# Attention denominators from running totals on GpSimd and DMA, and the values of two key tiles in one tiled stretch

### Which function is being tuned?

```python
def _L0_xattn_ref(x, cross_input, ...):
    att = jnp.einsum('bhqd,bhkd->bhqk', q, k) * scale
    att = jnp.where(causal[None, None], att, -jnp.inf)
    y = jnp.einsum('bhqk,bhkd->bhqd', jax.nn.softmax(att, axis=-1), v)
    attc = jnp.einsum('bhqd,bhkd->bhqk', qc, kc) * scale
    y = y + jnp.einsum('bhqk,bhkd->bhqd', jax.nn.softmax(attc, axis=-1), vc)
```

### What was edited?

The denominators come from running totals. Each step has a role: "p" and "d" open a total (the exponentials are written straight into it), "P" is added to its total by GpSimd, "D" by a DMA that accumulates from SBUF to SBUF and that GpSimd issues, and "N" is its own term. A group has 9 terms in place of 17, all terms of a sum in one slot, 22 additions on GpSimd (self-attention's diagonal tiles only in their valid columns) and 7 accumulating DMAs of up to 1 MB. The denominator has no PSUM bank of its own: it takes one of the 3 score banks in turn, and the maxima have 4 banks in place of 3. `weigh` of an even key tile is put off by a slot, so that two key tiles stand together. Terms, reciprocals and scalings that fall beyond a group's 38 slots run in the slots of the next group, and the loop over groups has 38 slots.

```diff
-        RING = 3
+        RING, SCORES = 4, 3
         ps_max = ctx.enter_context(nc.psum_tensor("ps_max", [P, RING, BANK], F32))
-        ps_score = ctx.enter_context(nc.psum_tensor("ps_score", [P, RING, BANK], F32))
+        ps_score = ctx.enter_context(nc.psum_tensor("ps_score", [P, SCORES, BANK], F32))
         ps_y = ctx.enter_context(nc.psum_tensor("ps_y", [P, BANK], F32))
-        ps_den = ctx.enter_context(nc.psum_tensor("ps_den", [P, BANK], F32))
...
-        PROBS, ADD_SLOTS = 8, 2
+        PROBS = 7
         prob = sb("prob", [P, PROBS, HG, BANK], F32)
-        prob_sum = sb("prob_sum", [P, ADD_SLOTS, HG, BANK], F32)
+        pool_sum, dma_sum = ([sb(f"{n}{a}", [P, HG, BANK], F32) for a in range(2)] for n in ("pool_sum", "dma_sum"))
...
-        def whole(s):
-            c, a, kt, *_ = steps[s]
-            return keys(a, kt) == P and not (a == SELF and kt * P >= c * BANK)
+        weigh_slot = [s + (1 if steps[s][2] % 2 or s in last_step else 2) for s in range(STEPS)]
+        PLAN = {(0, CROSS): "pdPPDPPDPNDPP", (0, SELF): "pPPP",
+                (1, CROSS): "pdPPDPPDPNDPP", (1, SELF): "pdPPDPPP"}
+        role = [PLAN[c, a][kt] for c, a, kt, *_ in steps]
+        sums = {"p": pool_sum, "P": pool_sum, "d": dma_sum, "D": dma_sum}
+        pool_adds = [s for s in range(STEPS) if role[s] == "P"]
+        dma_adds = [[s for s in range(STEPS) if role[s] == "D" and sum_of[s] % 2 == a] for a in range(2)]
+        in_ring = [s for s in range(STEPS) if role[s] not in "pd"]
+        def opening(s):
+            return max(i for i in range(s + 1) if role[i] == role[s].lower())
+        def home(s):
+            if role[s] in "pd":
+                return sums[role[s]][sum_of[s] % 2]
+            return prob[:, in_ring.index(s) % PROBS]
         terms = []
         for n in range(SUMS):
-            s = min(i for i in range(STEPS) if sum_of[i] == n)
-            while s <= last_step[n]:
-                of = [s]
-                while whole(s) and len(of) < TERM_STEPS and of[-1] < last_step[n] and whole(of[-1] + 1):
-                    of.append(of[-1] + 1)
-                slot = of[-1] + (ADD_DELAY if len(of) > 1 else 1)
+            of_sum = [s for s in range(STEPS) if sum_of[s] == n]
+            latest = min([i for i in range(STEPS) if sum_of[i] == n + 2] + [STEPS + i for i in range(STEPS) if sum_of[i] == n + 2 - SUMS]) - 1
+            found = [(weigh_slot[s], (s,)) for s in of_sum if role[s] == "N"]
+            for letters, delay in (("pP", 3), ("dD", 4)):
+                of = tuple(s for s in of_sum if role[s] in letters)
+                if of:
+                    found.append((min(latest, weigh_slot[of[-1]] + (delay if len(of) > 1 else 0)), of))
+            found = [(max(slot for slot, _ in found), of) for _, of in found]
+            for slot, of in sorted(found):
                 if terms:
                     before, slot_before = terms[-1]
                     slot = max(slot, slot_before + (sum_of[before[0]] != n))
-                terms.append((tuple(of), slot))
-                s += len(of)
+                terms.append((of, slot))
         TERMS = len(terms)
-        added = [i for i in range(TERMS) if len(terms[i][0]) > 1]
-        adds = [(i, s) for i in added for s in terms[i][0][1:]]
-        ADDS = len(adds)
...
-        REC_SLOT, SCALE_SLOT = 2, 6
-        rec_in_slot = {}
-        for n in range(SUMS):
-            rec_in_slot.setdefault(min(den_slot[n] + REC_SLOT, SLOTS), []).append(n)
+        term_slot = [slot for _, slot in terms]
+        den_slot = [term_slot[i] for i in last_term]
+        add_slot = [s + 0 * (role[s] == "D") for s in range(STEPS)]
+        copy_slot = [weigh_slot[last_step[n]] for n in range(SUMS)]
+        rec_slot = [den_slot[n] + 2 for n in range(SUMS)]
+        scale_slot = [den_slot[n] + 6 for n in range(SUMS)]
+        SLOTS = STEPS
+        LATE = max(scale_slot) + 1 - STEPS
+        def due(slots, s, g, late):
+            left = [(i, g - 1) for i, slot in enumerate(slots) if slot == s + STEPS and not (isinstance(g, int) and g == 0)]
+            return left + [(i, g) for i, slot in enumerate(slots) if slot == s and not late]
+        def item(s, h):
+            return s * HG + h + sum(slot % STEPS < s for slot in den_slot)
+        def den_item(n):
+            return (den_slot[n] % STEPS + 1) * HG + sum(slot % STEPS < den_slot[n] % STEPS for slot in den_slot)
+        ITEMS = STEPS * HG + SUMS
+        at = {item(s, h): (s, h) for s in range(STEPS) for h in range(HG)} | {den_item(n): n for n in range(SUMS)}
+        assert len(at) == ITEMS
...
-        slot_cost = [(BANK - steps[s][3] if s < STEPS else BANK) + 400 for s in range(SLOTS)]
-        slot_cost[0], slot_cost[1] = 0, slot_cost[1] // 2
+        slot_cost = [BANK - steps[s][3] + 800 + 0 for s in range(SLOTS)]
...
         block = ctx.enter_context(nc.Block())
+        def wait_bank(pe, g, i):
+            m, back = user_before(i, ITEMS, SCORES), 0
+            if m < 0:
+                if isinstance(g, int) and g == 0:
+                    return
+                m, back = m + ITEMS, 1
+            if isinstance(at[m], tuple):
+                s, h = at[m]
+                pe.wait_ge(prob_ready, (g - back) * PROB_COUNT + (s * HG + h + 1))
+            elif not (isinstance(g, int) and g - back - den_slot[at[m]] // STEPS < 0):
+                pe.wait_ge(den_copied, (g - back - den_slot[at[m]] // STEPS) * SUMS + (at[m] + 1))
...
@@ -921,21 +960,26 @@
                 for p in range(2):
                     pool.memset(ks[a][p][HL:HL + 1, :, :], SHIFT).then_inc(shift_set, 1)
-            def add(g, j):
-                i, s = adds[j]
-                q, first_step = added.index(i), terms[i][0][0]
+            def add(g, s):
+                c, a, kt, f, *_ = steps[s]
+                k, total = keys(a, kt), sums[role[s]][sum_of[s] % 2]
                 pool.wait_ge(prob_ready, g * PROB_COUNT + (s + 1) * HG)
-                total = prob_sum[:, q % ADD_SLOTS]
-                if s == first_step + 1:
-                    so_far = prob[:, first_step % PROBS]
-                    if not (isinstance(g, int) and g == 0 and q < ADD_SLOTS):
-                        m = user_before(q, len(added), ADD_SLOTS)
-                        pool.wait_ge(den_done, g * TERMS + (added[m] + 1 - (TERMS if m < 0 else 0)))
+                if role[s] == "P":
+                    j = pool_adds.index(s)
+                    pool.wait_ge(pv_done, g * STEPS + (opening(s) + 1))
+                    if not (isinstance(g, int) and g == 0 and j == 0):
+                        pool.wait_ge(pool_added, g * len(pool_adds) + j)
+                    pool.tensor_tensor(total[0:k, :, f:BANK], total[0:k, :, f:BANK], home(s)[0:k, :, f:BANK], ALU.add)\
+                        .then_inc(pool_added, 1)
                 else:
-                    so_far = total
-                    pool.wait_ge(prob_added, g * ADDS + j)
-                pool.tensor_tensor(total, so_far, prob[:, s % PROBS], ALU.add).then_inc(prob_added, 1)
+                    j, adds = dma_adds[a].index(s), len(dma_adds[a])
+                    pool.wait_ge(pv_done, g * STEPS + (opening(s) + 1))
+                    if not (isinstance(g, int) and g == 0 and j == 0):
+                        pool.wait_ge(dma_added[a], g * (16 * adds) + 16 * j)
+                    pool.sem_inc(dma_begun, 1)
+                    pool.dma_start(total[0:k, :, f:BANK], home(s)[0:k, :, f:BANK], accum_op=ALU.add)\
+                        .then_inc(dma_added[a], 16)
...
                     pe.wait_ge(shift_loaded[c][a], g * 16 + 16)
-                n = s * HG + h
-                if not (isinstance(g, int) and g == 0 and n < RING):
-                    pe.wait_ge(prob_ready, g * PROB_COUNT + (user_before(n, PROB_COUNT, RING) + 1))
-                last = pe.matmul(ps_score[0:k, n % RING, f:BANK], ks[a][p][0:HL + 1, h, kt * P:kt * P + k],
+                n = item(s, h)
+                wait_bank(pe, g, n)
+                last = pe.matmul(ps_score[0:k, n % SCORES, f:BANK], ks[a][p][0:HL + 1, h, kt * P:kt * P + k],
                                  qs[a][p][0:HL + 1, c, h, f:BANK], start=True, stop=True)
                 if a == SELF and kt * P >= c * BANK:
-                    last = pe.matmul(ps_score[0:k, n % RING, f:f + P], const.ident_bf[:, :], const.mask_kq[:, :],
+                    last = pe.matmul(ps_score[0:k, n % SCORES, f:f + P], const.ident_bf[:, :], const.mask_kq[:, :],
                                      start=False, stop=True, skip_group_check=True)
                 last.then_inc(score_psum, 1)
...
@@ -1035,16 +1076,17 @@
                 _, a, kt, f, *_ = steps[of[0]]
                 k = keys(a, kt)
                 n = sum_of[of[0]]
-                if i in added:
-                    pe.wait_ge(prob_added, g * ADDS + (adds.index((i, of[-1])) + 1))
-                    term = prob_sum[:, added.index(i) % ADD_SLOTS]
+                if role[of[-1]] == "P":
```

(167 more changed lines are left out.)

12 lines of the change are left out of this document (1 added, 11 removed).

### What did one profiled run look like?

How to read it: one execution, slowest core, us unless ns; L and a number is a source line. 1 busy time by engine, 2 the same in 40 slices (tenths; PEclk the granted TensorE clock), 3 DMA queues, 4 the chain that set the end, 5 groups by cost and what they waited for, 6 DMA issues and landing times. The chain is left out here.

```text
span 3549.0 us, 63639 instructions
## 1 busy us (share of the span) xinstructions
PE 3203.9 (90%) x19253; PEld 1267.4 (36%) x19254; DVE 2145.8 (60%) x4127; ACT 1682.7 (47%) x3230; POOL 1860.5 (52%) x698
## 2 busy tenths in 40 slices
PE   6998998999989999999999999999999999777391
PEld 3444444444433333333333333333333333133150
DVE  4433433443457777777677776777777777167246
ACT  4222222222205666566566665656656666545012
POOL 2010010100026878779788787878878878733304
PEclk9999999999979999999999999999999999899695
DMA  5032140230361511221121122123112111053356
GB/s 181 30 136 71 48 157 32 86 126 24 114 186 52 166 46 40 67 67 46 43 72 46 38 69 50 39 65 76 43 41 70 46 37 46 23 194 125 139 174 207
DMA packets 192753, 294.73 MB, mean 83 GB/s; under 512 B 37311, under 2 KB 105841, under 8 KB 190770
## 3 DMA queue, kind: packets, MB, share of 16 engines
q1 hardware_dynamic: 179858, 244.67, 23.5%
q0 software_dynamic: 12576, 45.95, 3.8%
HBM read 174.92 MB, written 114.84 MB: 82 GB/s over the span
## 5 line engine op out<-in xcount | busy, mean ns | idle before, releaser
L1094 ACT ACTIVATE prob<-ps_score 128x512 f32<-128x512 f32 (+4 forms) x2432 | 1195.1, 567 | 640.9 <-PE ps_score L1009 510.6
L1125 DVE TENSOR_REDUCE part_cross<-ps_max 128x1 f32<-128x400 f32 (+1 forms) x2048 | 1040.6, 567 | 305.9 <-PE ps_max L992 301.0
L938 POOL TENSOR_TENSOR prob_sum<-prob_sum,prob 128x2048 f32<-128x2048 f32 x224 | 1014.9, 4531 | 35.5 <-ACT prob L1094 18.7
L992 PE MATMUL ps_max<-ks,qs 96*128 96x400 f16 (+5 forms) x2816 | 952.8, 342 | 18.7 <-DMA qs<-qc_scratch 16.2
L1009 PE MATMUL ps_score<-qs,ks 97*128 97x512 f16 (+4 forms) x2432 | 859.4, 368 | 39.6 <-DMA qs<-max_row 15.5
L1028 PE MATMUL ps_y<-prob,vs 128*32 128x512 f32 (+4 forms) x4864 | 613.4, 577 | 7.8 <-ACT prob L1094 4.2
L938 POOL TENSOR_TENSOR prob_sum<-prob 128x2048 f32<-128x2048 f32 x112 | 508.3, 4539 | 164.6 <-ACT prob L1094 164.6
L992 PEld LDWEIGHTS ps_max<-ks,qs 96*128 96x128 f16 x2816 | 273.0, 97 | 784.6 <-DVE part_cross L1125 412.5
L1125 DVE TENSOR_REDUCE part_self<-ps_max 128x1 f32<-128x512 f32 (+3 forms) x768 | 395.3, 552 | 211.1 <-PE ps_max L995 109.4
L1009 PEld LDWEIGHTS ps_score<-qs,ks 97*128 97x128 f16 (+1 forms) x2432 | 239.0, 99 | 295.0 <-ACT prob L1094 98.7
L603 DVE SCALAR_TENSOR_TENSOR strips<-ps,b_heads,strips 128x512 f16<-128x512 f32 (+1 forms) x160 | 110.2, 703 | 198.0 <-ACT strips L509 197.7
(11 more groups left out here) (242 smaller groups left out, 4017.6 us busy)
## 6 DMA issues: line engine op xcount, KB each, us to landing
ks<-kc_scratch SPq DMA_DIRECT2D x51, 400.2 KB, 5.8
rec<-rec_scratch SPq DMA_DIRECT2D x256, 64.0 KB, 2.1
qs<-qc_scratch SPq DMA_DIRECT2D x102, 128.0 KB, 7.2
vs<-vc_scratch SPq DMA_DIRECT2D x17, 768.0 KB
kc_scratch<-strips SPq DMA_DIRECT2D x32, 400.2 KB, 3.3
vc_scratch<-v_out SPq DMA_DIRECT2D x48, 256.0 KB, 2.3
qs<-q_scratch SPq DMA_DIRECT2D x96, 128.0 KB, 5.1
ks<-k_scratch SPq DMA_DIRECT2D x48, 256.0 KB, 4.9
```

The costliest lines, as they stand in the source:

```text
L938: pool.tensor_tensor(total, so_far, prob[:, s % PROBS], ALU.add).then_inc(prob_added, 1)
L992: last = pe.matmul(bank[:, 0:n_k], qs[a][p][0:HL, c, h, t * P:(t + 1) * P], ks[a][p][0:HL, h, k0:k0 + n_k], start=True, stop=True)
L1094: act.activation(prob[0:k, s % PROBS, h, f:BANK], ps_score[0:k, n % RING, f:BANK], ACT.Exp, scale=SCALE / WEIGHT ** 2).then_inc(prob_ready, 1)
L1125: dve.tensor_reduce(part[a][:, u, i:i + 1], bank[:, 0:n_k], AX.X, ALU.max).then_inc(max_done, 1)
```

### What were the times without the change?

| | |
|---|---|
| time, median of 3 (lowest to highest) | 3544.65 us (3542.41 to 3547.39) |
| profiled execution: time, span | 3550.68 us, 3549.0 us |
| busy over the span: PE, DVE, ACT, POOL | 90%, 60%, 47%, 52% |
| scores L1009, values L1028, denominators L1047 | x2432, x4864, x896 + x1280 |
| additions on POOL L938 (of 128x2048) | x224 + x112 |
| POOL L304, issue of a DMA | x4, 916 ns each |
| q0, the queue of the DMAs that POOL issues | 45.95 MB, 3.8% of 16 engines' span |

### What was predicted before the run?

TensorE was taken to bound the attention stage; 12 us a group from columns and stretches gave 190 us for 16 groups, less about 30 us for waits, ends and traffic: 3385 us predicted, range 3335 to 3470.

### Did it help?

Change in run time: -3.9%.

The changed kernel takes 3405.42 us (median of 4, 3401.81 to 3411.59) against 3544.67 us before (3542.41 to 3547.39): ratio 0.9609, 95% interval 0.9592 to 0.9625. It is 139 us faster. The profiled execution has a span of 3400.2 us, against 3549.0 us.

The account below looks back on a forecast made before the run.

Parts of the forecast that it names:

- TensorE bounds the stage: Attention stage before the change: TensorE is the bound, busy 1664 of 1710 us; a group takes 126.7 us.
- Fewer columns of terms (the products with ones), 4.2 us a group: Denominator products on TensorE: 7168 columns per head fall to 4608; 2560 columns at 1.64 ns save 4.2 us a group.
- Each tiled stretch costs 0.25 us of entry and exit, and 31 fewer are 7.7 us a group: Tiled stretches on TensorE: falling from 55 to about 24 a group, at 0.25 us each, saves 7.7 us.
- All of that is time saved as long as no other engine takes over: Attention stage: the 12 us a group saved on TensorE all lie on the path unless another engine becomes the bound.
- VectorE has room at 92 of 115 us a group, the fourth bank is help: VectorE in the attention stage: 92 us of work fits in 115 a group, with a fourth bank as help.
- the sum of columns and stretches: TensorE savings in the attention stage: 4.2 us from columns and 7.7 us from stretches, together 12 us a group.
- GpSimd fits at 101 us a group, its DMAs are fast enough: GpSimd's additions, scalings and DMA issues: 101 us a group against TensorE's 115; DMAs have three steps, about 9 us.
- 30 us off for waits on totals, the first and last group, and traffic: Deduction of about 30 us for waits on totals, end groups and 7 MB a group of accumulating traffic.
- the 190 us that stood before it: Whole attention stage before deductions: 12 us a group saved on TensorE, 190 us for 16 groups.

### Why the time came close to the forecast, and which steps did not

The main cause of the 139 us: TensorE, which bounds the attention stage, got less to do for the denominators, and a fourth bank let it run ahead of VectorE. Undone step by step, the new denominators and group tails, with what came along with them (another spread of the maxima over the slots, one `prob` tile less), brought the kernel from 3543 to 3469 us (74 us), the fourth bank for maxima from there to 3415 us (54 us), and the pairing of the values to 3405 us (10 us, with times that overlap). The order matters a little: with pairs in place the fourth bank is worth 69 us, and with three banks the pairing brought nothing (3474 us with it, 3469 without). Denominators and tails were not tried apart; that the columns are paid for was measured the other way round, since 4608 more columns of denominators a group cost 105 us, which makes the 2560 that were saved worth 58 us.

The figures by group below split the time between the starts of TensorE's matmuls, over 13 of the 16 groups, into three: the time of the columns, the entry into and exit from tiled stretches (runs of float32 products that stand side by side in column tiles, one for each head), and the rest, which is mostly waits.

**TensorE bounds the stage.** Right. PE was busy 1664 of 1710 us before and 1512 of 1550 us after, and with every denominator product done twice the kernel took 3510.2 us, 85% of the expected extra.

**Fewer columns of terms (the products with ones), 4.2 us a group.** Right: the columns of the denominators went from 11.95 to 7.68 us a group.

**Each tiled stretch costs 0.25 us of entry and exit, and 31 fewer are 7.7 us a group.** The price was right: between the kernel with paired and with single values it is 0.24 us for each of 18 stretches. The count was off: the kernel before had 51 stretches a group and not 55, since some terms already stood together, so 27 went, and 7.1 us. The Trainium skill, TensorEngine Tiling (Array Packing), section Key Properties, says that a change of tiling mode drains TensorE; the trace agrees in that a stretch has a price, those 0.24 us.

**All of that is time saved as long as no other engine takes over.** This is the step that failed. Saved stretches became waits. A stretch of two steps lasts 1.85 us, for which VectorE gets no new maxima; the matmuls of maxima then come in a denser run, 0.39 us apart, while VectorE takes 0.57 us for one. The scores behind it wait for ScalarE more often too, 349 times against 120 without pairs (1250 to 2800 us). So with the values single again the kernel took 3415.4 us, 10 us more and not 66 us: entry and exit rose by 4.3 us a group, but the waits fell by 3.2. In the kernel before, pairing alone even cost 51 us (3594.0 us), since its waits rose by 8.1 us a group and only 5.1 us of entry and exit were saved.

**VectorE has room at 92 of 115 us a group, the fourth bank is help.** The average was right and the conclusion wrong. With three banks the changed kernel took 3474.5 us, outside the forecast range of 3335 to 3470. A bank that I had given no term in the sum was worth 69 us, against 10 us for the pairing. It is also what filled the gap left by the failed step: the sum of columns and stretches matched the measured difference a group (11.5 against 10.8 us) because the fourth bank kept the waits, 7.8 us a group before, at 8.5 us. With three banks they are 13.8 us. So the closeness of the number is in part luck: two things that the sum left out, the waits that pairs bring and the bank that bridges them, nearly cancelled.

**GpSimd fits at 101 us a group, its DMAs are fast enough.** Right for the chain: GpSimd was busy for 1341 of 1550 us, 100 us a group; the accumulating DMAs landed after 7.8 us, under the 9 us between two, and in the stage GpSimd waited for one of them 1.3 us in all. The Trainium skill, DMA: Bandwidth & Descriptors, section SWDGE vs HWDGE vs iDMA, ties accumulation in a DMA to GpSimd's queue; the trace has the price of that, 0.91 us of GpSimd for each issue.

**30 us off for waits on totals, the first and last group, and traffic.** Too small: 51 of the 190 us that stood before it did not come, so that the time is 20 us over the forecast. In the traces, whose spans lie 149 us apart where the medians differ by 139, the 13 groups in the middle gave 141 where 155 were due, and the other three with the ends 8 where 36 were due. Without the accumulating DMAs the kernel took 3376.4 us, so these alone cost 29 us. And the first groups lost time too. The windows of 1120 to 1160 us, before and after (length, busy of PE, PEld, DVE, ACT, POOL, granted clock, DMA share, GB/s):

```profile
1120.00:1160.00 40.00, 39.33 (x287) 13.63 (x285) 29.14 (x59) 26.03 (x54) 28.47 (x8) 1.00 0.35 123
```

```profile
1120.00:1160.00 40.00, 31.71 (x216) 11.43 (x212) 23.43 (x47) 21.49 (x43) 31.74 (x11) 0.91 0.70 258
```

The timelines of the changed kernel there, of VectorE and of PE (the idle time before, and its releaser, in brackets):

```profile
1153.56 0.25 DVE L1211 RECIPROCAL rec_flat<-den_flat 128x16 f32<-128x16 f32 x1 [9.14 <-DMA den_flat<-den]
```

```profile
1154.30 0.51 PE L1035 MATMUL ps_max<-ks,qs 96*128 96x400 f16 x1 [7.49 <-DVE part_cross L1187]
```

A one-time fill of a scratch buffer was issued at 1130 us, and the small DMA that brings a denominator to VectorE lands late. VectorE stands 9.1 us in front of its reciprocal, and PE 7.5 us for want of a bank. The accumulating DMAs are not the cause: with them left out VectorE stood there for 11.4 us and PE for 9.7 us, at the same share of 0.70. That the fill made the small DMA late is read from its place and was not tried by itself. Full DMA engines alone did not stop PE: in the kernel before the fill was issued at 1146 us, the share was 1.02 from 1150 to 1180 us, and PE was busy all that time.

### What carries over to other kernels?

Before counting work taken off the busiest engine as time, look at the distances between the starts of its instructions: an engine that the view has at 97% busy can be held up for a buffer time and again, as here with 8 us of waits in a group of 116. A consumer with almost a quarter of its time free still stops a producer whose work comes in runs; ask how many buffers lie between them, and price one more buffer by an experiment before rearranging the work. Merging phases that a second engine has to sit out is worth its saved switches only with the buffers to bridge the longer phase: the same pairing brought 10 us with four banks, nothing with three, and cost 51 us in the kernel before, with three as well.

### What did the runs show of the hardware that was not expected?

One more PSUM bank between TensorE and VectorE was worth 54 to 69 us, 1.6% to 2%, with VectorE busy for 77% of the stage and PE with next to no idle time in the page's view.

The DMAs that accumulate from SBUF to SBUF moved their bytes more slowly than the others beside them. From 1230 to 2850 us of the changed kernel (queue: packets, MB, share of 16 engines):

```profile
q0 software_dynamic: 14144, 103.03, 32.8%
q1 hardware_dynamic: 72111, 90.31, 23.1%
```

103.03 MB over 0.328 x 16 x 1620 us are 12.1 GB/s an engine, against 15.1 GB/s for the other queue at the same time, though its packets are 7.3 KB and the others' 1.3 KB on average. 112 such DMAs of up to 1 MB, most of them hidden, cost the kernel 29 us.

With these DMAs the five stops of TensorE in which it waits for nothing that the profile shows, one to every two groups, took 4.9 to 5.3 us each; without them 3.1 to 3.5 us. Why was not tried.
